# Attention rebuilt: slots of batch 0 placed by TensorE, head pairs in two row halves, maxima and projections ahead of the branch

## The edit

Heads p and p+8 form pair p: head p's slots lie in rows 0 to 50 and head p+8's in rows 64 to 114 of one column block, so each stack has 8 blocks in place of 16, and a pair's two matmuls use the two row halves. The slots of batch 0's queries and keys, and of batch 1's keys, are placed by TensorE with 0/1 selection matrices (`pick_one`, `pick_many`) and evacuated by ScalarE. The queries of batches 1 to 3 and the keys of batches 2 and 3 still go by DMA, in 12 transfers of half the size or less; most key transfers stand behind the branch. Twelve maxima of batch 0 come ahead of the branch, into four banks; key and value projections are spread over the kernel; GpSimd splits the later keys and negates the later maxima. Each unit scores one or two pairs ahead. TensorE multiplies zeros 11 times at the start. The recurrent layer is not changed.

```diff
-K_LEVEL = [0, 1, 2, 0, 1, 0]
-Q_LEVEL = [0, 0, 0, 1, 1, 2]
+K_LEVEL = [0, 0, 0, 1, 1, 2]
+Q_LEVEL = [0, 1, 2, 0, 1, 0]
...
-        PRE = H // 2
+        PRE = 12
...
-            for b in range(NB):
-                sp.wait_ge(k_split_done, b + 1)
-                sp.wait_ge(kst_filled if b else kst0_filled, b or 3)
-                for t in range(NTERM):
-                    sp.dma_start(k_stack[b][DH * t:DH * (t + 1), :, :], k_split[:, b, K_LEVEL[t], :])\
-                      .then_inc(k_stacked[b], 16)
...
+            sp.wait_ge(q_rest_split, 3)
+            sp.wait_ge(q_copied, 3)
+            stack_queries(range(8))
+            sp.wait_ge(mT_copied, 1)
+            sp.wait_ge(q_pairs_ready, 1)
+            stack_max(q_pair[:, :, 0:S], 0, m_t[:, 0, :])
+            stack_queries(range(8, 2 * NTERM))
...
+                    if n == 1:
+                        sp.wait_ge(k_later_split, 2)
+                        sp.wait_ge(kst_filled, 2)
+                        stack_keys(k_pair[2], k_split[:, 2, :, :], k_stacked[2])
...
+            def key_pairs(i):
+
+                act.wait_ge(k_picked, i + 1)
+                nc.scalar.activation(k_pair[0][:, 2 * i:2 * i + 2, :], SB[1 - i % 2][:, :, :], ACT.Identity,
+                                     bias=col("k_ones")).then_inc(k_pairs_ready, 1)
...
+                    if b == 0:
+                        act.wait_ge(k_slot_picked, u + 1)
+                        nc.scalar.activation(k_pair[1][:, u, :], MI[:, :], ACT.Identity, bias=col("k_ones"))\
+                            .then_inc(k_slot_ready, 1)
...
+            def pick_keys(dst, p, b):
+
+                for e in range(2):
+                    pick(dst, 0, e, pick_many, 0, p, k_split[:, b, 0, :], True, False)
+                    pick(dst, 1, e, pick_one, 3, p, k_split[:, b, 1, :], True, False)
+                for e in range(2):
+                    pick(dst, 0, e, pick_one, 0, p, k_split[:, b, 1, :], False, True)
+                    last = pick(dst, 1, e, pick_one, 2, p, k_split[:, b, 2, :], False, True)
+                return last
+
+            pe.wait_ge(zeroed, 1)
+            for _ in range(11):
+                MM(SA[0][:, :], junk[:, 0, 0:P], junk[:, 0, :], start=True, stop=True)
...
+                    for i in range(4):
+                        for e in range(2):
+                            rows_ = slice(64 * e, 64 * e + ROWS)
+                            p = 4 * half + i
+                            MM(SB[n % 2][:, e, S * i:S * (i + 1)], k_pair[b][rows_, p, P * t:P * (t + 1)],
+                               q_pair[rows_, p, S * b:S * (b + 1)], start=(i == 0), stop=False, skip_group_check=True)
...
+                    turned()
+                    for pair_no in todo:
+                        score(pair_no)
+                    placed()
...
+                    def pairs_at(n):
+                        return [p for p in ([2 * n - 1, 2 * n] if n <= 10 else [n + 10]) if p < NB * PAIRS]
```

More of the change, by code:

```diff
@@ L298, in perceiver_kernel @@
         neg_max_done = sem("neg_max_done")
+        neg_step = sem("neg_step")
         mT_done = sem("mT_done")
         mT_copied = sem("mT_copied")
-        m_stacked = sem("m_stacked")
-        m_stacked_hi = sem("m_stacked_hi")
+        m_stacked = [sem(f"m_stacked{i}") for i in range(2)]
         unit_scored = sem("unit_scored")
@@ L404, in perceiver_kernel, with score_bank, max_column, max_levels @@
         dve_post = sem("dve_post")
-        PRE = H // 2
[L408 to L417, removed]
+        PRE = 12
+        FIRST_BANKS = [(SA[0][:, :], SA[1][:, :]), (MI[:, :], OT[:, :])]
+        BANK_OF_PAIR = [0, 1, 0, 1, 0]
+        BANK_BEFORE = {2: 0, 3: 1, 4: 2, 6: 4}
+        def score_bank(pair_no, e):
+            if pair_no == 5:
+                return SB[0][:, e, :]
+            return FIRST_BANKS[BANK_OF_PAIR[pair_no] if pair_no < 5 else 0][e]
+        def max_column(p, e):
+            return 8 * (p // 4) + 4 * e + p % 4
+        def max_levels(b, part):
+            return [m_split[:, b, 24 * part:24 * part + 24].rearrange("p (e l i) -> p e l i", e=2, l=3)[:, :, i, :]
+                    for i in range(3)]
+        def stack_rows(e, t):
+            return slice(64 * e + DH * t, 64 * e + DH * (t + 1))
         def col(name, n=P):
@@ L470, in _ @@
[L470 to L485 removed]
+            sp.dma_start(rows_sb[:, :, :], rows).then_inc(s_rows_wo, 16)
@@ new lines, in _, with stack_keys, stack_queries @@
+            sp.dma_start(wo_sb[:, :], wo).then_inc(s_rows_wo, 16)
+            def stack_keys(stack, level, done, parts=range(2 * NTERM)):
+                for part in parts:
+                    e, t = divmod(part, NTERM)
+                    sp.dma_start(stack[stack_rows(e, t), :, :], level[64 * e:64 * e + 64, K_LEVEL[t], :])\
+                        .then_inc(done, 16)
+            def stack_queries(parts):
+                for part in parts:
+                    e, t = divmod(part, NTERM)
+                    sp.dma_start(q_pair[stack_rows(e, t), :, S:TOK], q_split[64 * e:64 * e + 64, Q_LEVEL[t], S:TOK])\
+                        .then_inc(q_stacked, 16)
@@ L543, in _ @@
                     .then_inc(mask_ready, 1)
-                if b == 0:
-                    for later in (2, 3):
-                        pool.memset(k_stack[later][:, :, :].bitcast(F32), ONES_PAIR).then_inc(kst_filled, 1)
+            pool.wait_ge(s_mask, 16)
+            prepare_mask(0)
+            pool.wait_ge(q_copied, 3)
+            rest = slice(S, TOK)
+            pool.tensor_tensor(q_r[:, rest], q_f[:, rest], q_split[:, 0, rest], ALU.subtract).then_inc(q_rest_split, 1)
+            pool.wait_ge(q_rest_split, 1)
@@ L551, in _ @@
+            split_keys(1)
+            pool.wait_ge(flag_done, 1)
+            with pool.If(pool.value_load(go_general[0:1, 0:1]) != 0):
+                pool.nop()
+            with pool.Else():
+                for b in range(2, NB):
+                    split_keys(b)
+                for b in range(1, NB):
+                    for part in range(2):
+                        negate_max(b, part)
             pool.nop()
@@ L692, in _ @@
[L692 to L707, removed]
+            nc.scalar.activation(q_split[:, 0, 0:S], SA[0][:, 0:S], ACT.Identity, bias=col("bq")).then_inc(q_copied, 1)
@@ L1006, in residual @@
                 nc.vector.tensor_tensor(x1[:, b, :], MI[:, 0:DM], xb[:, b, :], ALU.add).then_inc(x1_done, 1)
-            for h in range(PRE - 1):
-                head_max(h)
+            for n in range(6):
+                head_max(n)
             dve.wait_ge(sum_done, 1)
@@ L1013, in _ @@
                 .then_inc(open_done, 1)
-            head_max(PRE - 1)
+            for n in range(6, 8):
+                head_max(n)
+            dve.wait_ge(count_done, 1)
+            nc.vector.tensor_copy(go_general[:, :], MI[0:1, 0:1]).then_inc(flag_done, 1)
             negate_max(0, 0)
-            dve.wait_ge(count_done, 1)
-            nc.vector.tensor_copy(go_general[:, :], OT[0:1, 0:1]).then_inc(flag_done, 1)
-            dve.wait_ge(s_rows, 16)
+            for n in range(8, PRE):
+                head_max(n)
+            dve.wait_ge(s_rows_wo, 32)
             dve.wait_ge(flag_done, 1)
@@ L1073, in general_block @@
-                dve.wait_ge(g_step, g_n + 11)
+                for part in range(2):
+                    V.tensor_tensor(of_part(neg_max_rest, part), of_part(neg_max, part), levels[part][0], ALU.subtract)\
+                        .then_inc(g_step, 1)
+                dve.wait_ge(g_step, g_n + 11)
+                for part in range(2):
+                    V.tensor_copy(levels[part][1], of_part(neg_max_rest, part)).then_inc(g_step, 1)
+                dve.wait_ge(g_step, g_n + 13)
+                for part in range(2):
+                    V.tensor_tensor(levels[part][2], of_part(neg_max_rest, part), levels[part][1], ALU.subtract)\
+                        .then_inc(neg_max_done, 1)
@@ L1074, in general_block @@
+                dve.wait_ge(g_fade, n + 1)
+                for part in range(2):
+                    of_heads = o_run.rearrange("p (e f i) d -> p f e i d", e=2, f=2)[:, part]
+                    V.tensor_tensor(of_heads, of_heads, fade[:, 8 * part:8 * part + 8]
+                                    .rearrange("p (e i o) -> p e i o", e=2, o=1).to_broadcast([P, 2, 4, DH + 1]),
+                                    ALU.mult).then_inc(g_step, 1)
+                dve.wait_ge(g_step, g_n + 15)
                 dve.wait_ge(oT_done, n + 1)
@@ L1524, in unit, with score @@
-            def unit(n, todo):
+            MM(SA[0][:, 0:S], wq_sb[:, :], xn_t[:, 0:S], start=True, stop=True).then_inc(q_done, 1)
+            pe.wait_ge(xnT_copied, 2)
+            MM(MI[:, 0:TOK - S], wq_sb[:, :], xn_t[:, S:TOK], start=True, stop=True).then_inc(q_done, 1)
+            def score(pair_no):
+                b, p = divmod(pair_no, PAIRS)
+                if b == 0:
+                    pe.wait_ge(k_pairs_ready, p // 2 + 1)
```

(154 more changed lines are left out.)

541 lines of the change are left out of this document (298 added, 243 removed).

## What the kernel has to compute

```python
# x (4,128,128), ctx (4,2048,128), mask True = masked; 16 heads of 8 dims
Q = (layernorm(x) @ Wq.T + bq).split_heads(); K = (ctx @ Wk.T + bk).split_heads(); V = ...
scores = where(mask, -inf, Q K^T / sqrt(8)); A = softmax(scores)
x1 = x + (A V).merge_heads() @ Wo.T + bo
...                       # a gated recurrent layer over 128 steps (16 heads, chunks of 4), group norm
...                       # a layer norm and an int4-quantised linear layer with a low-rank part
```

## Baseline

| what | before |
|---|---|
| median time | 294.19 us |
| the profiled execution's own time | 287.31 us |
| its span | 285.5 us |
| busy PE / DVE / ACT / POOL | 144.0 / 187.4 / 82.6 / 73.9 us |
| DMA busy share of the core's 16 engines, 0 to 10, 20 to 30, 42 to 60 us | 0.63, 0.97, 0.56 |
| granted TensorE clock, 10 to 20, 20 to 30, 30 to 60, 60 to 80, 80 to 135 us | 1.00, 0.66, 0.50, 0.81, 1.00 |
| VectorE busy, 20 to 30, 30 to 42, 60 to 80 us | 6.40, 0, 15.46 us |

### Its profile

One profiled execution on the slowest core, in us unless ns is written; L12 is line 12 of the kernel. 1 busy time (PEld: TensorE's weight loads), 2 busy tenths in 40 slices (PEclk: granted clock), 3 DMA queues, 4 the chain that ended last, 5 costly groups with the idle time before them and its releaser, 6 DMA issues.

```text
span 285.5 us, 4466 instructions
## 1 busy us (share of the span) xinstructions
PE 144.0 (50%) x1690; PEld 94.5 (33%) x1707; DVE 187.4 (66%) x546; ACT 82.6 (29%) x125; POOL 73.9 (26%) x112
## 2 busy tenths in 40 slices
PE   0890005248998999889389492997000000003244
PEld 0360001023345556555137482995000000003233
DVE  6887006248886767210389399399988888897551
ACT  2380030003445544556255841024410000000400
POOL 9159800000000000000001016750822676730000
PEclk9996555557999999999759956899855555555555
DMA  6269555554000360000000000000000000000001
GB/s 171 88 101 116 73 86 69 77 89 99 1 4 3 96 182 2 4 0 2 0 3 2 3 0 1 2 2 2 0 1 0 0 0 0 1 0 0 0 0 37
DMA packets 9305, 9.42 MB, mean 33 GB/s; under 512 B 1408, under 2 KB 8112, under 8 KB 9280
## 3 DMA queue, kind: packets, MB, share of 16 engines
q1 hardware_dynamic: 7816, 7.52, 13.4%
q0 software_dynamic: 432, 1.18, 2.9%
q10 hardware_dynamic: 1032, 0.39, 0.9%
HBM read 4.85 MB, written 0.26 MB: 18 GB/s over the span
## 4 chain that ended last, share of the span: by engine, by line
DVE 39%; PE 30%; DMA 14%; ACT 7%; issue 7%; SPq 2%; ACTq 1%; DVEq 0%
DMA q_stack<-q_split 8%; DMA q_stack<-m_t 5%; PE SB L1543 4%; PE SA L1507 4%; DVE dot_terms L1376 4%; PE OT L1564 4%; DVE terms L1382 3%; PE SA L1762 3%; PE SB L1546 3%; DVE k_stack L1386 3%; DVE k_stack L1339 3%; DVE k_stack L1380 3%; DVE k_stack L1343 2%; DVE junk L969 2%; ACT probs L751 1%
## 5 line engine op out<-in xcount | busy, mean ns | idle before, releaser
L969 DVE CUSTOM_DVE_ANT_0 junk<-SA,mask_neg 128x512 bf16<-128x512 f32 x64 | 42.3, 689 | 39.7 <-PE SA L1507 32.1
L751 ACT ACTIVATE probs<-SB 128x1024 f32<-128x1024 f32 x32 | 32.7, 1024 | 45.7 <-PE SB L1546 26.6
L1507 PE MATMUL SA<-k_stack,q_stack 128*128 128x512 bf16 x55 | 23.9, 452 | 32.7 <-DMA q_stack<-q_split 23.2
L1789 PE MATMUL SB<-probs,w_rd 32*128 32x128 f32 x16 | 1.5, 457 | 57.9 <-DVE probs L1401 57.9
L554 POOL MEMSET mask_sb<- 128x24 f32 x1 | 0.1, 124 | 105.7 <-DVE x L1006 105.7
L1543 PE MATMUL SB<-q_stack,k_stack 128*128 128x128 bf16 x256 | 25.6, 224 | 2.0 <-DMA q_stack<-m_t 1.3
L1543 PEld LDWEIGHTS SB<-q_stack,k_stack 128*128 128x128 bf16 x256 | 19.4, 100 | 10.5 <-issue 4.0
L1546 PE MATMUL SB<-neg_id,mask_bf 128*128 128x512 bf16 x56 | 21.7, 388 | 0.0
L1564 PE MATMUL OT<-probs,v_ones 128*9 128x128 f32 x512 | 20.7, 274 | 1.4 <-ACT probs L751 1.0
L1507 PEld LDWEIGHTS SA<-k_stack,q_stack 128*128 128x128 bf16 x64 | 6.1, 101 | 46.2 <-issue 30.7
L1789 PEld LDWEIGHTS SB<-probs,w_rd 32*128 32x128 f32 x16 | 1.1, 318 | 58.7 <-DVE probs L1401 58.7
(11 more groups left out here) (316 smaller groups left out, 360.2 us busy)
## 6 DMA issues: line engine op xcount, KB each, us to landing
k_stack<-k_split SPq DMA_DIRECT2D x24, 128.0 KB
ctx_sb<-in_ctx_t SPq DMA_DIRECT2D x1, 768.0 KB, 6.3
mask_sb<-in_mask POOLq DMA_DIRECT2D x1, 768.0 KB, 19.9
k_f<-in_w_qry SPq DMA_DIRECT2D x1, 512.0 KB, 3.9
q_stack<-q_split POOLq DMA_DIRECT2D x3, 128.0 KB, 13.6
q_stack<-q_split SPq DMA_DIRECT2D x3, 128.0 KB
x_sb<-in_x SPq DMA_DIRECT2D x1, 256.0 KB, 3.0
ctx_sb<-in_ctx_t SPq DMA_DIRECT2D x1, 256.0 KB, 5.1
```

The source lines that it names most:

```text
L751: nc.scalar.activation(probs[:, n % 3, :, :], SB[n % 2][:, :, :].rearrange("p a (c s) -> p (a c) s", c=4), ACT.Exp, scale=SCALE).then_inc( ...
L969: nc.vector.tensor_tensor_reduce(junk[:, n % 2, :], SA[n % 2][:, :], mask_neg[:, b, :], 1.0, -3.0e38, ALU.add, ALU.max, head_maxima[:, b, ...
L1507: nc.tensor.matmul(SA[n % 2][:, :], q_stack[:, h, S * b:S * (b + 1)], k_stack[b][:, h, :], start=True, stop=True).then_inc(score_done, 1)
```

## Forecast, written ahead of the run

Attention was taken as bound first by transfers, then by computation. Unit 0 32 us earlier plus 3 us less from there, 35 us in sum with the recurrent layer unchanged, gave 259 us, range 250 to 271.

## Timing with the edit

Run time went down by 7.3%.

The changed kernel took 269.44 us (median of 10 runs, 266.51 to 271.76). The kernel before, run beside it, had a median of 294.19 us (287.98 to 295.57). The ratio is 0.927, 95% interval 0.917 to 0.937. Applied to 294.19 us the ratio gives 272.7 us, a gain of 21.5 us; the profiled executions differ by 21.7 us in span. Single executions of the changed kernel lay between 264.0 us (mean granted clock 0.757) and 271.8 us (0.732): the shorter ones are mostly those with the higher clock, and the comparisons use like with like.

What follows compares the result with a forecast made beforehand.

Steps and rivals of the forecast that it cites:

- The main cause: Attention start: waits for DMA transfers of batch 0's query slots and negated maxima bind first; the change takes batch 0's slot transfers off.
- The first score: Start of attention: first score matmul at about 18 us, with batch 0's slots placed by TensorE.
- The placing of the queries: Ahead of the first score: TensorE's placing matmuls for the queries estimated at 3 to 4 us.
- The first unit: Unit 0 of attention: starts at about 31 us, 32 us earlier, as the maxima's transfer meets a short queue.
- twelve maxima: Between first score and unit 0: twelve maxima at 0.69 us plus read and hand-over, some 0.8 us, end near 28 us.
- From the first unit to x1: Attention's units up to the moments of x1: 75 us in place of 78 us, 3 us less.
- eight units of batch 0: Within the units: a pair, a placing and a second evacuation each, about 2.8 us, 22 us for the eight.
- three units with two pairs: Within the units: three units bound by four maxima, 9.5 us together.
- the later units: Within the units: 21 units with at most one pair at 1.75 us each, 37 us.
- the end: Last part of the stage before x1: unchanged, 6 us.
- The recurrent layer: Layer behind attention: unchanged, adding nothing to the gain.

## Afterwards

### Why the prediction was right in direction and too high in size

**The main cause is what the prediction named.** Attention had waited for slots copied by DMA. With batch 0's slots copied by DMA again and all else of the change kept, the kernel took 286.78 us beside 289.09 us of the kernel before (ratio 0.992), where the whole change has 0.927. Of the 7.3% that the change takes off, 6.5 points (5 to 8 by the intervals), some 19 us, went with the placing by TensorE; with the copies kept, pairs in row halves, more maxima ahead of the branch and spread projections brought about 2 us. In the profiled executions the first exp came 15.4 us later with the copies; the 6.5 us that were lost behind it also appear in a kernel without the copies, so how much of the 19 us they share is open; 15.4 us is what the trace ties to the copies directly. Only moving the transfers does not do it: with batch 0's query columns first, the kernel before had its first score 8.7 us earlier and the same time (ratio 0.998).

**The first score, forecast at about 18 us.** It came at 15.5 us. The placing of the queries was estimated at 3 to 4 us and took 1.53 us.

**The first unit, forecast at 31 us, 32 us earlier.** It came at 34.3 us, 28.5 us earlier. This step failed, by a wait that the profile of before did not have in its chain: TensorE jumps over the general branch's code, 4.3 us of standing still. Before, the same jump (3.9 us, between the turning of the maxima at 52.1 us and the next score at 56.0 us) lay beneath the transfer of the maxima. With the general branch left out the stretch shrank from 3.99 to 0.04 us and the first exp came 3.8 us earlier. The forecast that twelve maxima end near 28 us was also off: they ended at 29.8 us though they began some 2 us earlier. Two key projections took 3.64 us at a granted clock of 0.55 to 0.59, where three other executions with the same code up to there had 1.98 us at 1.00, and the negation in between took 2.7 us and not 1.2 us beside GpSimd's splitting.

**From the first unit to x1, forecast at 75 us, 3 us less than before.** It took 82.3 us, 4.3 us more than before. The terms, by the starts of the exps (the forecast's add up to 74.5 us): the first unit up to its exp, 1.7 us, left out of the forecast; eight units of batch 0 22 us forecast, 24.9 us measured; three units with two pairs 9.5 and 11.8 us; the later units 37 and 38.3 us (20 intervals of 1.91 us, where 1.75 was forecast); the end 6 and 5.7 us. This step failed too: it counted TensorE at full clock and left out the wait for ScalarE to evacuate the projections. The stage starts at half clock. The first three units take 11.4 us, where three later ones of batch 0 take 2.2 us each: in the first two, placings, scores, masks and values took 0.54 to 1.04 us in the chain against 0.32 to 0.61 us later, an estimate from these rows of 2.6 us, and TensorE waited another 1.62 us for ScalarE to evacuate the value and key projections. From 71.6 to 75 us the same rows were long once more, an estimate of 1.3 us. So half clock is some 4 us of the 7.3 us by which this stage missed. The last unit of batch 0 took 4.1 us, with a value projection (1.16 us) and the wait for the evacuation before it.

That half clock lengthens the units was shown on the kernel without the general branch: its clock fell to 0.50 as batch 1 began, and 18 added matmuls with unused results, in TensorE's two idle times, kept it at 1.00 there. The three intervals between exps behind that point went from 15.0 to 11.3 us, the first three of the stage from 11.5 to 10.2 us, and the kernel took 259.83 us (ratio 0.908) in place of 266.45 us (0.923), intervals that just overlap. What share of the 11.5 to 10.2 us the added matmuls have is open, as a kernel without them also had 10.2 us. The three units with two pairs are short of overlap as well: a pair's scores wait for the maxima of the pair before, and TensorE, in order, waits with them (0.58 and 0.47 us in the chain, several times per unit); no run took that apart. The row halves bring less than assumed: eight scores take 0.33 us in the chain, 0.44 us before, often followed by an empty 0.16 us, and the units without a maximum 1.42 to 1.66 us, 1.54 us before.

**The recurrent layer, forecast as unchanged, a term put at nothing.** Its code is unchanged; the stretch took 147.2 us in place of 144.75 us in the profiled executions. That is more than one pair of executions. Five traces of kernels with the change and without added matmuls (the changed kernel, batch 0's slots copied by DMA, no general branch, GpSimd's split moved, twice) have 147.1 to 147.3 us from the moments of x1 to the end; the two of the old form have 144.75 and 145.0 us, and the kernel with the added matmuls 144.9 us. What differs is TensorE's clock. It rose from 0.50 only 13 to 15 us after the moments of x1 in those five, and 8 to 9 us after them in the other three; 4 to 7 us more at half clock on a busy TensorE lose half of that, an estimate of 2 to 3 us. The stretch from 10 to 15 us after them, in the kernel before, the changed one, and the one with the added matmuls (the clock is the third number from the end):

```profile
150.75:155.75 5.00, 5.00 (x94) 3.32 (x98) 4.76 (x9) 2.26 (x4) 1.28 (x1) 1.00 0.00 0
126.58:131.58 5.00, 5.00 (x85) 2.93 (x78) 4.78 (x8) 1.73 (x4) 1.41 (x1) 0.70 0.00 0
121.40:126.40 5.00, 4.79 (x101) 3.33 (x102) 4.79 (x8) 2.29 (x4) 1.07 (x1) 1.00 0.00 0
```

Why it rose later with the change is open.

Together: 3.5 us at the first unit, 7.3 us in the stage and 2.5 us behind it are the 13 us between the forecast gain of 35 us and the 21.7 us of the profiled executions. Half clock has a part in all three, the jump in the first. That the first score came 2.5 us earlier than forecast hid part of the miss; that was luck.

### What to carry to other kernels

When a long wait is taken out, look for what ran beneath it: here a jump over code, 4 us, came into the chain as soon as the transfer above it was gone. A start that comes earlier is worth its microseconds only if the stages behind run at the same pace; do not count TensorE's matmuls at full speed behind an idle time, where the rows here often, though not always, show about 0.50, and try matmuls with unused results in short idle times. Before an edit is credited with a gain, compare the clock of the code that it did not touch: here such code took 1.98 or 3.64 us. And a single execution that is 3% faster than the median is no gain until it is timed: 260.46 us became 267.06 us.

### What the runs showed of the hardware that was not expected

- TensorE stood still for 4.3 and 3.9 us at its jump over the general branch; in the chain 3.99 us became 0.04 us where the branch and the reading of its flag were left out.
- After TensorE had idled 2.26 us the granted clock was 0.50 from 60 to 70 us; with the idle time filled it was 1.00 there. After the same 1.53 us of idle time and the same code the clock was 0.57 in two executions and 1.00 in three.
- In an unchanged layer TensorE's clock rose 13 to 15 us after the layer's start in five traces and 8 to 9 us after it in three, and the layer took 2.1 to 2.5 us longer in the five.
- 24 transfers of 16 and 64 KB onto 8 partitions each took 18.5 us; on TensorE the placing of all of batch 0's queries took 1.53 us, that of two key pairs 1.08 us, and the evacuation after each 1.03 to 1.11 us.
- A 128x8 cast on VectorE took 1.01 us beside a two-input GpSimd instruction, 0.17 us alone.
- The same program lay between 264.0 and 271.8 us on one core, mostly longer where the mean granted clock was lower (0.757 at the shortest, 0.732 at the longest).
